# First layer: twelve-column tap groups, eight columns summed on ScalarE, and GpSimd makes two of eight window arguments

## The diff under test

The columns summed one at a time on ScalarE go from 12 to 8 of the 32, and the two groups for GpSimd, ScalarE and VectorE grow from 10 to 12 columns each, at the same steps of a band. GpSimd's share of the window arguments goes from units 1, 3 and 7 of a band to units 3 and 7; unit 1 goes to VectorE. The first band has all its arguments on VectorE in both kernels.

```diff
-VA = 12
-VP = 10
+VA = 8
+VP = 12
 NP = (NV - VA) // VP
 SUM_SLOTS = 6
 NBAND_BUF = 4
 NABC = 3
-POOL_UNITS = (1, 3, 7)
+POOL_UNITS = (3, 7)
```

## The program it belongs to

```python
h = jax.nn.relu(jnp.einsum('bchw,co->bohw', x, w1) + b1[None, :, None, None])
ks = jax.nn.relu(jnp.einsum('bohw,o->bhw', h, w2[:, 0]) + b2[0]) * 20.0 + 1.0
sigma = ks / 3.0
logits = -gauss_kernel[None, None, None] / (2.0 * sigma[..., None, None] ** 2)
wgt = jnp.exp(logits)
wgt = wgt / jnp.sum(wgt, axis=(-2, -1), keepdims=True)      # 81 taps
...
low_freq = sum over the 81 taps of shifted x * wgt
enhanced = x + low_freq                                      # then normalised by mean and variance
```

## The kernel as it stood

| what | value |
|---|---|
| median of the timed runs | 857.33 us (855.52 to 884.44) |
| the profiled execution, time and span | 855.47 us, 853.7 us |
| spans of the cores in it | 847.8 to 853.7 us |
| busy share of the span: PE, DVE, ACT, POOL | 83%, 76%, 58%, 76% |
| first layer | from the start to about 345 us |
| chain of waits over 0 to 345 us, its largest lines | ACT L690 13.6%, ACT L664 11.4%, issue 11.0%, PE L446 10.7%, POOL L1192 8.1% |

### Profiler output for the unedited kernel

The page is one execution under the profiler, slowest core; times in us unless marked ns, Lnnn a source line. Parts: engine busy times, 40 slices in busy tenths (PEclk is TensorE's granted clock), DMA queues, the critical chain, the costliest instruction groups (busy, mean ns, idle before and its releaser), DMA issues.

```text
span 853.7 us, 19739 instructions; the slowest of 8 cores (847.8 to 853.7 us)
## 1 busy us (share of the span) xinstructions
PE 709.3 (83%) x7951; PEld 367.9 (43%) x7951; DVE 646.7 (76%) x758; ACT 492.6 (58%) x1051; POOL 649.1 (76%) x453
## 2 busy tenths in 40 slices
PE   5788888888888877356988998899889988898886
PEld 2576676676667666112233332333233333333332
DVE  0667676767776775698798989888888888888950
ACT  2899999999999996324243434343534353324221
POOL 2277787888888786268789888988898889888880
PEclk9699998999999998555999999999999999999999
DMA  8633333344432120056568676867686768676762
GB/s 220 198 102 102 101 115 101 105 122 133 124 104 63 53 65 15 12 99 120 114 137 168 136 156 136 170 136 155 137 169 137 155 137 167 138 156 137 159 138 55
DMA packets 32724, 105.56 MB, mean 124 GB/s; under 512 B 4355, under 2 KB 4858, under 8 KB 30714
## 3 DMA queue, kind: packets, MB, share of 16 engines
q0 software_dynamic: 14256, 51.12, 31.9%
q1 hardware_dynamic: 18090, 52.97, 22.2%
q10 hardware_dynamic: 288, 0.21, 0.1%
HBM read 36.13 MB, written 16.78 MB: 62 GB/s over the span
## 4 chain that ended last, share of the span: by engine, by line
PE 31%; DVE 27%; ACT 20%; issue 13%; POOL 6%; DMA 2%; SPq 0%; DVEq 0%; ACTq 0%; POOLq 0%
DVE work L1031 12%; PE bank L543 12%; ACT work L690 6%; ACT work L664 5%; PE bank L446 4%; DVE bank L1031 4%; PE bank L528 4%; POOL work L1192 3%; PE bank L515 3%; DVE work L1039 3%; ACT work L793 2%; PE bank L479 2%; PE bank L378 2%; ACT work L671 2%; DMA image<-in_x 2%
## 5 line engine op out<-in xcount | busy, mean ns | idle before, releaser
L1031 DVE TENSOR_TENSOR work<-bank,image 128x1024 f32<-128x1024 f32 (+1 forms) x264 | 307.3, 1201 | 59.6 <-PE bank L515 59.5
L1242 POOL TENSOR_TENSOR work<-work 128x1024 f32<-128x1024 f32 (+1 forms) x99 | 248.2, 2507 | 61.6 <-DVE work L1039 58.3
L543 PE MATMUL bank<-image,l1c 64*64 64x512 f32 x2304 | 282.3, 594 | 0.0
L446 PE MATMUL bank<-work 128*64 128x128 f32 (+1 forms) x2304 | 152.7, 282 | 19.5 <-ACT work L690 19.5
L515 PE MATMUL bank<-work,sel_sf 54*64 54x512 bf16 x1170 | 112.6, 406 | 54.7 <-DVE work L1031 25.5
L446 PEld LDWEIGHTS bank<-work 128*64 128x64 f32 x2304 | 129.8, 147 | 53.1 <-ACT work L690 34.7
L690 ACT ACTIVATE work<-work 128x1024 f32<-128x1024 f32 x128 | 134.4, 1050 | 14.1 <-DVE work L910 7.1
L1192 POOL TENSOR_TENSOR work<-l0c,work 128x1024 f32<-128x1024 f32 x45 | 106.5, 2367 | 28.1 <-ACT work L684 22.2
L543 PEld LDWEIGHTS bank<-image,l1c 64*64 64x64 f32 x2304 | 83.2, 133 | 99.7 <-issue 84.5
L910 DVE TENSOR_TENSOR work<-l0c,bank 128x1024 f32<-128x1024 f32 x83 | 99.1, 1210 | 28.7 <-PE bank L446 27.5
L515 PEld LDWEIGHTS bank<-work,sel_sf 54*64 54x64 bf16 x1170 | 32.2, 107 | 187.1 <-DVE work L1031 93.3
(11 more groups left out here) (116 smaller groups left out, 847.4 us busy)
## 6 DMA issues: line engine op xcount, KB each, us to landing
work<-work POOLq DMA_DIRECT2D x96, 512.0 KB, 4.8
out<-work SPq DMA_DIRECT2D x64, 256.0 KB, 4.1
image<-in_x SPq DMA_DIRECT2D x15, 1024.0 KB, 7.7
work<-in_xt SPq DMA_DIRECT2D x51, 256.0 KB, 3.5
work<-in_xt SPq DMA_DIRECT2D x17, 288.0 KB, 4.5
image<-in_x SPq DMA_DIRECT2D x4, 256.0 KB, 6.2
work<-work POOLq DMA_DIRECT2D x3, 256.0 KB, 3.6
l1c<-in_l_const SPq DMA_DIRECT2D x1, 571.5 KB
```

Source lines behind the costliest of these rows:

```text
L446: mm = pe.matmul(low_ps[m % 2][C * s:C * s + C, out_lo:out_hi], xt_sb[:, NG * q + j, s, :], moving[s][:, lo:hi], start=(j == 0), stop=(j = ...
L543: mm = pe.matmul(conv_ps[C * h:C * h + C, s, :], wconv_sb[C * s:C * s + C, t, :], Y[C * s:C * s + C, r0:r0 + 2, dx:dx + W], start=False, s ...
L1031: dve.tensor_tensor(dst.rearrange("p (r w) -> p r w", w=W), spread.rearrange("p (r w) -> p r w", w=W), E[:, r0:r0 + rows_of(i), dx:dx + W] ...
L1242: pool.tensor_tensor(a, a, prod[DMA_PAIRS[k][0]][:, 0:n], ALU.add).then_inc(pool_done, 1)
```

## A guess before measuring

ScalarE was taken to set the pace, busy 20.6 of 21 us. Its 1.65 us a band, 25 us over 15 bands plus 1.4 us ahead, gave 26 us at most; 14 us taken: 857.3 - 14 = 843 us, range 831 to 855.

## Measured

New time over old: 1.0214, so slower.

| kernel | median, us | ratio to the kernel before, 95% interval |
|---|---|---|
| before | 856.42 | |
| the change | 874.33 (872.79 to 875.06) | 1.0214 [1.0186, 1.0241] |

The change makes the kernel 18 us slower, by 1.9 to 2.4%. The forecast was 14 us faster. In the tables the medians hold all runs of a kernel, and the ratios leave out those in which the cores of one die had a lower clock.

A forecast was written before the change was run, and what follows sets the result against it.

The forecast's parts named there:

- ScalarE saves 1.65 us a band: ScalarE, 15 bands: four column sums (1.4 us) and a 0.58 us copy go, two group exponentials grow 0.33 us; 26 us at most.
- A little over half of that shows, 14 us: Whole kernel: of at most 26 us saved on ScalarE, 14 us shows, as TensorE and VectorE also carry the chain.
- VectorE's room: VectorE over a band: one more argument, 1.21 us, and about 0.2 us in each of two reductions; 15.7 of 17.8 us.
- The new argument stands ahead of the normalised blur, which GpSimd waits for: Step 6 on VectorE: the added argument precedes the blur that GpSimd's sum and then its unit 3 argument wait for.
- GpSimd loses an argument of 2.37 us a band: GpSimd, each band: loses 2.37 us and gains about 0.6 us, expected to help with the late normalised blur.
- In bands with the low clock part of the saving shows: Bands with lower TensorE clock: twenty blur matmuls take 1.91 us against 1.07, so only part of ScalarE's saving shows.
- The strongest way to a slower kernel: Every band: VectorE's added 1.6 us lies on the chain; 15 times 0.4 us net, 863 us; slower by over 2%: 0.04.

## Afterwards

### Why the prediction missed

The main cause of the measured 18 us: the change moves one window argument of eight, unit 1's, from GpSimd to VectorE, and there it stands at step 6 (every engine goes through a band in eight steps, 0 to 7, one for each unit), in a stretch where VectorE works without a pause and TensorE, GpSimd and ScalarE all wait for its results. Moved alone it gave 873.5 us against 855.3 us before, the whole loss. With the same number of arguments on VectorE but another unit's moved, to another step, the kernel took 844.7 or 844.8 us. The 18 us are of two parts: each band's path became longer, and TensorE's granted clock fell to its lower level, 1.2 GHz, in more bands (a low stretch; a band without one is a full-clock band).

- *ScalarE saves 1.65 us a band.* Right in its parts: the copy is 0.58 us, the group's exponential grew from 0.875 to 1.007 us (0.13 us where 0.17 was expected). With the new column groups alone, which take 1.12 us of a band off ScalarE, the kernel fell from 855.3 to 847.6 us, a full-clock band from 18.60 to 17.99 us. ScalarE did set the pace before.
- *A little over half of that shows, 14 us.* This step failed. In the changed kernel ScalarE has 3 us a band to spare (busy 17.7 of 20.7 us), so nothing of its saving shows. Work was taken from the engine that sets the pace and put where the next path runs: VectorE's way from step 5's argument to step 7's takes 3.99 us with the new column groups alone and 5.12 us in the change, and a full-clock band went from 17.99 to 19.11 us with it. The forecast took VectorE's room from its sum over a band (15.7 of 17.8 us), and the sum was about right (15.1 us). The room lay at other steps.
- *The new argument stands ahead of the normalised blur, which GpSimd waits for.* Seen, but priced only as a share of the gain that is lost. GpSimd's wait for the blur there is 1.61 us, TensorE's 1.15 us. Making the blur first didn't help: the kernel took 889.1 us, as ScalarE then waited 1.64 us for the argument. That GpSimd loses an argument of 2.37 us a band, which was to help, bought nothing: GpSimd is busy 14.1 of 21 us where it was busy 17.6 to 17.8.
- *In bands with the low clock part of the saving shows.* The clock was taken as given, and this is the larger part of the loss. TensorE waits more (3.45 us of a full-clock band, 19.11 - 15.66, against 2.80 us before, 18.61 - 15.81), and on one core (7) the clock falls in 12 of the 13 bands from the second to the fourteenth, where it fell in 7. These bands took 253.7 us before and take 271.8 us now. Of the 18.1 us between them, 6.6 us are the longer full-clock band (19.11 - 18.60, 13 times) and 11.5 us are bands longer than that: 253.7 - 13 x 18.60 = 11.9 us before, of which 1.6 us are in a band at the full clock, and 271.8 - 13 x 19.11 = 23.4 us after, nearly all by a low stretch. With TensorE's waits filled by useless matmuls the changed kernel took 849.1 us, and on core 4 the clock fell in none of the 13 bands.
- *The strongest way to a slower kernel: VectorE's added work lies on the chain in every band, 0.4 us net, 863 us.* This is what happened, and its chance was set too low. Its price was near for a full-clock band (0.51 us) and short by the low clock's part.

The 0.51 us come out of two runs: the new column groups alone shorten the full-clock band by 0.61 us (18.60 to 17.99), and unit 1's argument on top of them lengthens it by 1.12 us (to 19.11). Which links make up the path of 17.99 us was not followed. Nor was it tried whether filled waits would also speed up the kernel before, which has low stretches too. How TensorE's waits bring the clock down stays open; that filling them keeps it up is shown.

### What to carry to other kernels

Before work is moved to an engine with idle time, look where in the period that idle time lies: on top of the same lighter ScalarE work (847.6 us), one argument of 1.2 us cost 27 us at the step where three engines waited for VectorE (874.3 us) and nothing at two others (844.7 and 844.8 us). Relief of the engine that sets the pace is worth no more than the distance to the next path, and the moved work must not lie on that path. Where TensorE's granted clock changes between bands, sort the bands by it first: here a path that was 1.1 us longer cost 2.1 us a band once the low clock is counted (273.5 against 245.8 us over 13 bands).

### What the runs showed of the hardware

- From 46 to 319 us of the changed kernel no single wait of TensorE's matmuls on core 4 was longer than 2.3 us (those for the normalised blur 1.2 us at most, 14.9 us in 13 waits); yet its clock fell to 1.2 GHz in every one of the 13 bands, mostly once and for about 3.5 us, and a band with such a stretch is 1.6 us longer than one without. The Trainium skill, "TensorE: Matmul & The Clock Gate", section "A second HAM failure mode: psum-queue depth-cycling", tells of a kernel whose short idle times between groups of matmuls make the clock go up and down; the bands here, 20.7 us at a mean clock of 0.92 one after the other, agree.
- More work can be faster: 30 unused matmuls a band, 2.2 us of TensorE's time, took 25 us off the changed kernel (874.3 to 849.1 us).
- The low stretches keep step with the bands: with the argument of unit 7 or unit 3 moved to VectorE they came in every second band of core 4 (18.0 and 19.5 us by turns, 17.8 and 19.7 us), with unit 1's in every one.
